# First scores directly behind the first queries in a fused attention and expert block

## The chip, the cores and the metric

The kernel runs on one core of a Trainium2 chip. The metric is the device time of one execution in microseconds, the median of several runs. A profile of one execution of the kernel before is at hand; all its times count from the start of its span.

## What is computed

The input x is 8 batches of 256 rows of 256 numbers, the context 8 batches of 120 rows of 192. First gated cross attention with 8 heads of 64, then a gated mixture of 8 experts (two per row) with a shared expert:

```
q = layernorm(x) @ Wq;  k = context @ Wk;  v = context @ Wv      (8 heads of 64)
attn = softmax(q k^T / 8)
x = x + tanh(g_xattn) * (attn v @ Wout + bout)
h = layernorm(x)
w = top 2 of softmax(h @ gate_w), divided by their sum
y = sum over e of w[e] * ((silu(h @ w_gate[e]) * (h @ w_up[e])) @ w_down[e])
x = x + tanh(g_ffn) * (y + (silu(h @ ws_gate) * (h @ ws_up)) @ ws_down)
```

## The kernel before, in words

All products but the router's are made in three passes. Each operand is split into a high part (a rounded copy, made by ScalarE) and a low part (what the copy leaves out, made mostly by VectorE as a subtraction, line 852), and high-high, high-low and low-high are added in PSUM (`product`, line 1293).

The attention goes batch by batch, two tiles of 128 rows each. Every engine has its own block of the program, with a function `step(b, odd, g)` that lists what the engine does in step b: parts of batch b (scores, maximum, exponentials, values), of batch b+1 (transposes of the normed rows, query projections), of batch b-1 (turning the probabilities, attention times values, output projection) and of b-2 (second layer norm, router). `over_batches` (line 355) calls it for steps 0 and 1, in a loop for 2 to 5, and for 6 to 8. An engine runs its list strictly in the order written. Semaphores tie the lists together: TensorE's scores wait for both low parts of the queries (`q_lo`), the turn of the probabilities (line 1339) for both normalised tiles from POOL (`norm_ready`), the low part of the values (`v_lo`) and, for batch 0, for the low parts of batch 1's queries (`q_lo` at 4).

Ahead of `over_batches` each engine has a prologue for batch 0. TensorE's is at lines 1472 to 1482: turns of the identity (`keep_busy(n, bank)`, n transposes of a constant that nobody reads), the context's transposes, `transposes(0)`, keys, both halves of the queries of batch 0, then `transposes(1)`, `values(0, 0)` and four more identity turns. Step 0 then has the scores of batch 0, the query projections of batch 1 and 26 identity turns (line 1461, through `begun_early`, which is true for batch 1 alone: its transposes stand in the prologue, and its queries go to banks of their own).

ScalarE's prologue (767 to 778) has the high parts of the matrices (`matrix_high(n)`: 0 queries, 1 keys, 2 values, 3 output), `transposed(1)` (high part of batch 1's transposed rows) and the tanh of the two gates. VectorE's (1030 to 1052) has the low parts (`matrix_low(n)`), `layer_norm(1)`, `transposed(1)`, and waits for the tanh and for the rows of batches 2 to 7 (`s_x`). POOL's (559 to 563) has `prepare(1)` (reciprocal standard deviations of batch 1), and then the product of the output bias with the gate's tanh; `add_bias(b)` (line 520) adds that to batch b's rows in step b. SP issues all input transfers at the start without waits: rows of batch 0, context, key weights, query weights, rows of batch 1, value weights, gates, output weights, bias, other rows, then expert weights.

Behind the attention come the 8 tiles of the shared expert, the routing, and the routed tiles, with their rows scattered and gathered through HBM.

Of the kernel before, what the change touches and what calls it, by code (L numbers as in the profile page):

```python
# [25 lines left out]
def build(nc, x, ctx_in, g_xattn, g_ffn, wq, wk, wv, wo, bout, gate_w, w_gate, w_up, w_down,  # L26
# [43 lines left out]
    with es:  # L70
# [254 lines left out]
        def has(n):  # L325

            return not isinstance(n, int) or 0 <= n < B
# [9 lines left out]
        def begun_early(b):  # L337

            return isinstance(b, int) and b == 1

        def query_banks(n):
            return (BC0, BD) if begun_early(n) else (BA0, BA1)

# [142 lines left out]
        def _(pool):  # L486
# [28 lines left out]
            def normalise(b, j):  # L515
                pool.wait_ge(rden_ready, QT * b + j + 1)
                nc.gpsimd.tensor_tensor(prob[:, j], prob[:, j], rden[:, j].unsqueeze(2).to_broadcast([P, HEADS, M]),  # L517
                                        ALU.mult).then_inc(norm_ready, 1)

            def add_bias(b):  # L520

                pool.wait_ge(xn_ready, b + 1)
                r = rows[:, bass.ds(b * QT, QT)]
                nc.gpsimd.tensor_tensor(r, r, bias[:].unsqueeze(1).to_broadcast([P, QT, H]),
                                        ALU.add).then_inc(biased, 1)

            def step(b, odd, g):
                if has(b - 2):
                    prepare2(b - 2)
                if has(b):  # L530
                    normalise(b, 0)
                if has(b - 2):
                    keep_rows(b - 2)
                if has(b + 2):
                    prepare(b + 2)
                if has(b):
                    normalise(b, 1)
                    add_bias(b)

            prepare(0)  # L540
# [16 lines left out]
                                    pattern=[[1, P]], channel_multiplier=-1).then_inc(const_ready, 1)  # L557

            prepare(1)
            pool.wait_ge(s_b, 16)  # L560
            pool.wait_ge(tanh_ready, 1)
            nc.gpsimd.tensor_scalar(bias[:], bias[:], tg[:, 0:1], None, ALU.mult).then_inc(bias_ready, 1)
            pool.wait_ge(bias_ready, 1)
            over_batches(pool, step)


# [78 lines left out]
        def _(act):  # L645
# [25 lines left out]
            def exp(b, j):  # L671

                act.wait_ge(max_ready, QT * b + j + 1)
                sc = SCORES[j][:, :, 0:4 * M].rearrange("p c (h k) -> p c h k", k=M)
                for h in range(HEADS):
                    i = nc.scalar.activation(prob[:, j, h], sc[:, h // 4, h % 4], ACT.Exp, bias=mx[:, j, h:h + 1],  # L676
                                             accum_out=den[:, j, h:h + 1])
                i.then_inc(exp_ready, 1)

            def values(b):  # L680
                act.wait_ge(v_done, b + 1)
                act.wait_ge(vz_zero, 1)
                v = vz[:, HI].rearrange("p (g a) (c d) -> p g (a c) d", a=2, c=2)[:, :, 0:4:3]
                nc.scalar.copy(v, BE[0:M].rearrange("p (g a d) -> p g a d", g=PAIRS, a=2)).then_inc(v_hi, 1)
# [46 lines left out]
            def step(b, odd, g):  # L731
                if has(b - 1):
                    turned(b - 1)
                if has(b + 1) and not begun_early(b + 1):
                    transposed(b + 1)
                if has(b):
                    exp(b, 0)
                if has(b - 1):
                    attended(b - 1, 0)
                    attended(b - 1, 1)  # L740
                if with_first_rows(b):
                    rows_high(0)
                if is_last(b):
                    act.wait_ge(biased, B)
                    silu(0, 0)
                if odd and more_context(g):
                    transposed_context(g + 1)
                if has(b):
                    exp(b, 1)
                    values(b)  # L750
                if has(b - 2):
                    keep_rows(b - 2)
                if has(b + 1):
                    projected(b + 1, 0)
                if has(b - 2):
                    normed(b - 2)
                if has(b + 1):
                    projected(b + 1, 1)
                if odd and more_context(g):
                    projected_keys(g + 1)  # L760

# [10 lines left out]
            projected(0, 0)  # L772
            projected(0, 1)
            matrix_high(2)
            transposed(1)
            matrix_high(3)
            act.wait_ge(s_g, 32)
            nc.scalar.activation(tg[:], gx[:], ACT.Tanh).then_inc(tanh_ready, 1)
            over_batches(act, step, shared_high)
            hidden_high(0, 0)  # L780
            rows_high(1)
# [67 lines left out]
        def _(dve):  # L849
# [132 lines left out]
            def step(b, odd, g):  # L982
                if has(b - 1):
                    turned(b - 1)
                if has(b):
                    maximum(b, 0)
                    maximum(b, 1)
                if has(b + 1) and not begun_early(b + 1):
                    transposed(b + 1)
                if has(b - 2):  # L990
                    layer_norm2(b - 2)
                if has(b):
                    denominator(b, 0)
                if has(b - 1):
                    attended(b - 1)
                if with_first_rows(b):
                    rows_low(0)
                if is_last(b):
                    hidden(0, 0)
                if odd and more_context(g):  # L1000
                    transposed_context(g + 1)
                if has(b + 2):
                    statistics(b + 2)
                if has(b):
                    denominator(b, 1)
                    values(b)
                if has(b + 1):
                    projected(b + 1, 0)
                if has(b + 1):
                    projected(b + 1, 1)  # L1010
                if odd and more_context(g):
                    projected_keys(g + 1, 0)
                if has(b - 1):
                    add(b - 1)
                if odd and more_context(g):
                    projected_keys(g + 1, 1)
                if has(b - 2) and not is_last(b):
                    logits(b - 2)
                if has(b - 1):
                    statistics2(b - 1)  # L1020
                if with_first_rows(b):
                    split_low(0, 0)
                if is_last(b):
                    hidden_low(0, 0)
                    rows_low(1)
                    split_low(0, 3)
                if has(b + 2):
                    layer_norm(b + 2)
# [14 lines left out]
            projected(0, 0)  # L1043
            projected(0, 1)
            layer_norm(1)
            matrix_low(2)
            transposed(1)
            matrix_low(3)
            dve.wait_ge(tanh_ready, 1)
            dve.wait_ge(s_x, 16)  # L1050

            dve.sem_inc(l_ready, 1)
            over_batches(dve, step)
            layer_norm2(B - 1)
# [210 lines left out]
        def _(pe):  # L1265
# [170 lines left out]
            def step(b, odd, g):  # L1436
                if has(b - 1):
                    turn(b - 1)
                if has(b):
                    scores(b, odd, g)  # L1440
                if has(b + 1) and not begun_early(b + 1):
                    transposes(b + 1)
                if is_last(b):

                    gate_up(0, 0)
                if has(b - 1):
                    attend(b - 1)
                if has(b) and has(b - 1):
                    values(b, odd)
                if with_first_rows(b):  # L1450
                    rows_in(0)
                if odd and more_context(g):
                    context_transposes(g + 1)
                if has(b + 1):
                    projections(b + 1, 0)
                if has(b - 2):
                    transposes2(b - 2)
                if has(b + 1):
                    projections(b + 1, 1)
                if begun_early(b + 1):  # L1460
                    keep_busy(26, BC1)
                if odd and more_context(g):
                    projected_keys(g + 1)
                if has(b - 1):
                    project_out(b - 1)
                if is_last(b):
                    rows_in(1)
                    gate_up(0, 1)
                if has(b - 2):
                    logits(b - 2)  # L1470

            keep_busy(12, BB0)
            context_transposes(0)
            keep_busy(5, BB0)
            transposes(0)
            keep_busy(3, BB0)
            projected_keys(0)
            projections(0, 0)
            projections(0, 1)
            transposes(1)  # L1480
            values(0, 0)
            keep_busy(4, BD)
            over_batches(pe, step)
            pe.wait_ge(l_ready, B)
            transposes2(B - 1)
# [78 lines left out]
```

## Time and profile before

| | |
|---|---|
| median of 3 runs | 466.13 us (463.56 to 467.25) |
| the profiled execution, its own time | 466.09 us |
| its span, first to last instruction | 464.2 us |
| TensorE's matmuls busy | 417.4 us (90% of the span) |
| VectorE busy | 322.9 us (70%) |
| ScalarE busy | 266.0 us (57%) |
| POOL busy | 228.9 us (49%) |

In the views PE is TensorE's matmuls, PEld its weight loads, DVE is VectorE, ACT is ScalarE, POOL is GpSimd and SP the queue of the transfers. An identity turn or a transpose shows as a MATMUL at its helper's line. Starts and durations are in microseconds. An instruction's duration runs to its end, and the next one on the engine can start a little before that.

### The profile page before, as it was taken

To read this page: it belongs to the slowest core of one execution; us is meant where nothing else is said; L and a number is where in the kernel's file an instruction comes from. 1 tells how busy PE (TensorE), PEld (TensorE's weight loads), DVE (VectorE), ACT (ScalarE), POOL (GpSimd) and SP (SyncE) were. 2 spreads that over 40 slices of the span, in tenths; PEclk is the share of its full clock that TensorE was granted. 3 is DMA by queue.
4 is the path that set the end of the run, shared out by engine and by line. 5 is a ranking of instruction groups with operands and counts; after the bars stand their busy time and mean duration, and the time that the engine had idled before them with its cause. 6 is when DMAs were issued, how large, how long until landed. Compare 5 with 4: busy or idle time off the path is not lost.

```text
span 464.2 us, 9656 instructions
## 1 busy us (share of the span) xinstructions
PE 417.4 (90%) x3356; PEld 404.6 (87%) x3356; DVE 322.9 (70%) x569; ACT 266.0 (57%) x611; POOL 228.9 (49%) x193
## 2 busy tenths in 40 slices
PE   7789989999989888999995998989898989989980
PEld 6779889989989878999995998989898989989980
DVE  5657678688686655886433697687887777776870
ACT  3466675765946864432323666666666667666550
POOL 6052342524505451127774267565655656765652
PEclk9999999999999999999997999999999999999997
DMA  7999500010000005777964233332332524333223
GB/s 201 329 350 274 144 1 25 2 38 23 0 23 25 1 23 185 275 240 250 295 226 123 62 52 49 62 52 39 45 70 35 82 35 67 61 47 43 28 23 34
DMA packets 44710, 45.72 MB, mean 98 GB/s; under 512 B 8764, under 2 KB 38396, under 8 KB 44668
## 3 DMA queue, kind: packets, MB, share of 16 engines
q1 hardware_dynamic: 37516, 35.83, 26.4%
q0 software_dynamic: 7152, 9.34, 12.3%
q8 instruction: 24, 0.39, 0.3%
q14 instruction: 18, 0.15, 0.1%
HBM read 26.21 MB, written 18.95 MB: 97 GB/s over the span
## 4 chain that ended last, share of the span: by engine, by line
PE 67%; DVE 10%; ACT 9%; issue 7%; DMA 2%; ACTq 1%; POOL 1%; DVEq 1%; POOLq 0%; SPq 0%
PE psum L1297 45%; PE psum L1507 14%; ACT prob L676 4%; PE psum L1405 2%; DVE pT L852 2%; PE psum L1352 1%; DMA xr<-in_L_xattn_Wk_dram 1%; ACT wgu L708 1%; PE psum L1390 1%; ACTq L311 1%; ACT wdn L708 1%; PE psum L1433 1%; PE psum L1274 1%; DVE stats L937 1%; POOL wgu L620 1%
## 5 line engine op out<-in xcount | busy, mean ns | idle before, releaser
L1297 PE MATMUL psum<-tx,wgu 128*128 128x256 f32 x960 | 122.7, 284 | 1.5 <-POOL wgu L620 0.8
L1297 PEld LDWEIGHTS psum<-tx,wgu 128*128 128x128 f32 x960 | 117.6, 191 | 2.0 <-POOL wgu L620 1.0
L1507 PE MATMUL psum<-wdn,hs 128*128 128x256 f32 x660 | 92.0, 287 | 4.8 <-issue 3.1
L1507 PEld LDWEIGHTS psum<-wdn,hs 128*128 128x128 f32 x660 | 83.5, 191 | 7.3 <-issue 6.9
L639 POOL DMA_INDIRECT out_dram<-ys,meta x39 | 64.7, 1658 | 41.2 <-DVE ys L1200 27.3
L719 ACT ACTIVATE hid<-psum 128x512 f32<-128x512 f32 (+1 forms) x62 | 34.1, 550 | 58.6 <-PE psum L1297 58.5
L972 DVE TENSOR_TENSOR psum<-hid,psum 128x512 f32<-128x512 f32 x48 | 33.3, 693 | 37.1 <-ACT hid L719 36.6
L517 POOL TENSOR_TENSOR prob<-prob,rden 128x960 f32<-128x960 f32 x16 | 28.6, 1791 | 53.1 <-DVE rden L907 52.8
L852 DVE TENSOR_TENSOR hs<-psum,hs 128x512 fp32r<-128x512 f32 (+1 forms) x62 | 38.8, 625 | 23.0 <-ACT hs L729 18.7
L676 ACT ACTIVATE prob<-psum,mx 128x120 f32<-128x120 f32 x128 | 44.4, 398 | 6.0 <-DVE mx L902 6.0
L852 DVE TENSOR_TENSOR wdn<-raw,wdn 128x512 fp32r<-128x512 f32 x46 | 46.4, 1008 | 0.5 <-ACT wdn L708 0.4
L620 POOL TENSOR_TENSOR wgu_other<-raw,wgu_other 128x1024 fp32r<-128x1024 f32 x12 | 31.8, 2648 | 22.7 <-ACT wgu_other L708 22.7
L729 ACT CAST hs<-psum 128x512 fp32r<-128x512 f32 x48 | 28.1, 585 | 23.2 <-DVE psum L972 23.2
L620 POOL TENSOR_TENSOR wgu<-raw,wgu 128x1024 fp32r<-128x1024 f32 x11 | 29.4, 2673 | 23.8 <-ACT wgu L708 23.8
L614 POOL DMA_INDIRECT xg<-xr,pos x32 | 31.0, 969 | 17.3 <-issue 16.7
L708 ACT CAST wdn<-raw 128x512 fp32r x46 | 28.6, 621 | 17.0 <-PE psum L1507 8.8
L708 ACT CAST wgu<-raw 128x1024 fp32r x34 | 35.4, 1049 | 2.3 <-issue 1.6
L676 ACT ACTIVATION_READ_ACCUMULATOR prob<-psum,mx 128x1 f32 x128 | 31.3, 245 | 0.0
L852 DVE TENSOR_TENSOR wgu<-raw,wgu 128x1024 fp32r<-128x1024 f32 x23 | 28.2, 1225 | 3.5 <-ACT wgu L708 1.6
L852 DVE TENSOR_TENSOR tx<-psum,tx 128x512 fp32r<-128x512 f32 (+1 forms) x31 | 19.3, 624 | 11.0 <-ACT tx L713 10.9
L1297 PE MATMUL psum<-xT,wq_s 128*128 128x256 f32 x192 | 26.5, 291 | 0.0
L689 ACT CAST pT<-psum 120x1024 fp32r<-120x1024 f32 x16 | 15.9, 1034 | 18.4 <-PE psum L1352 18.3
(183 smaller groups left out, 752.1 us busy)
## 6 DMA issues: line engine op xcount, KB each, us to landing
xg<-pad SPq DMA_DIRECT2D x19, 258.0 KB, 8.3
raw<-in_L_ffn_w_gate_dram SPq DMA_DIRECT2D x8, 512.0 KB, 5.0
raw<-in_L_ffn_w_up_dram SPq DMA_DIRECT2D x8, 512.0 KB, 6.2
raw<-in_L_ffn_w_down_dram SPq DMA_DIRECT2D x8, 512.0 KB, 7.9
xin<-xg SPq DMA_DIRECT2D x16, 256.0 KB, 2.7
out_dram<-rows SPq DMA_DIRECT2D x8, 256.0 KB, 2.1
ys<-out_dram SPq DMA_DIRECT2D x8, 256.0 KB, 2.7
out_dram<-ys SPq DMA_DIRECT2D x8, 256.0 KB, 3.3
```

Of the source, the lines that this page charges most:

```text
L517: nc.gpsimd.tensor_tensor(prob[:, j], prob[:, j], rden[:, j].unsqueeze(2).to_broadcast([P, HEADS, M]), ALU.mult).then_inc(norm_ready, 1)
L614: pool.indirect_dma_start(out=xg, out_offset=bass.IndirectOffsetOnAxis(ap=pos[:, k, j:j + 1], axis=0), in_=xr[k][:, j, :], in_offset=None) ...
L620: nc.gpsimd.tensor_tensor(group_split(g, LO, t), group_raw(e, g), f32(group_split(g, HI, t)), ALU.subtract).then_inc(w_lo[g], 1)
L639: pool.indirect_dma_start(out=out, out_offset=bass.IndirectOffsetOnAxis(ap=meta[:, t % METAS, j, 0:1].bitcast(U32), axis=0), in_=ys[:, t % ...
L676: i = nc.scalar.activation(prob[:, j, h], sc[:, h // 4, h % 4], ACT.Exp, bias=mx[:, j, h:h + 1], accum_out=den[:, j, h:h + 1])
L708: nc.scalar.copy(group_split(g, HI, t), group_raw(e, g)).then_inc(w_hi[g], 1)
L719: nc.scalar.activation(hid[:, h, 0:n], GATE[h][:, 0:n], ACT.Silu).then_inc(silu_ready, 1)
L729: nc.scalar.copy(flat(hs[h][:, HI]), UP[h]).then_inc(h_hi, 1)
L852: nc.vector.tensor_tensor(dst, src, hi, ALU.subtract).then_inc(done, 1)
L972: nc.vector.tensor_tensor(hid[:, h, 0:n] if narrow(t) else UP[h], hid[:, h, 0:n], UP[h][:, 0:n], ALU.mult) \
L1297: i = nc.tensor.matmul(dst, lhs(a, k), rhs(c, k), start=(n == 0 and u == 0), stop=(n == len(ks) - 1 and u == 2))
L1507: i = nc.tensor.matmul(YB[j], hs[h][:, a, m, j * P:(j + 1) * P], wdn[h][:, c, m], start=(h == 0 and m == 0 and u == 0), stop=(h == 1 and m ...
```

## The change

Only the order of work in the prologues and in step 0 is edited, and the number of identity turns; nothing is computed otherwise. On TensorE `transposes(1)` and `values(0, 0)` move from the prologue to behind the scores of step 0. On ScalarE `transposed(1)` moves between the two halves of batch 0's exponentials, the tanh behind `values(0)`, and `matrix_high(3)` behind batch 1's second query copy. On VectorE `matrix_low(2)` moves between the two maxima, `transposed(1)` and the wait for `s_x` behind the first denominator, `matrix_low(3)` and the wait for the tanh behind batch 1's query copies. On POOL the bias product moves behind the second normalisation of batch 0. The turns ahead of the steps go from 12, 5, 3 and 4 to 12, 9, 6 and 6, those in step 0 from 26 to 4, 8 and 8.

```diff
+        def is_first(b):
+            return isinstance(b, int) and b == 0
...
@@ POOL, step, and the prologue
                 if has(b):
                     normalise(b, 1)
+                    if is_first(b):
+                        pool.wait_ge(s_b, 16)
+                        pool.wait_ge(tanh_ready, 1)
+                        nc.gpsimd.tensor_scalar(bias[:], bias[:], tg[:, 0:1], None, ALU.mult).then_inc(bias_ready, 1)
+                        pool.wait_ge(bias_ready, 1)
                     add_bias(b)
...
             prepare(1)
-            pool.wait_ge(s_b, 16)
-            pool.wait_ge(tanh_ready, 1)
-            nc.gpsimd.tensor_scalar(bias[:], bias[:], tg[:, 0:1], None, ALU.mult).then_inc(bias_ready, 1)
-            pool.wait_ge(bias_ready, 1)
             over_batches(pool, step)
@@ ScalarE, step, and the prologue
                 if has(b):
                     exp(b, 0)
+                if is_first(b):
+                    transposed(1)
...
                 if has(b):
                     exp(b, 1)
                     values(b)
+                if is_first(b):
+                    act.wait_ge(s_g, 32)
+                    nc.scalar.activation(tg[:], gx[:], ACT.Tanh).then_inc(tanh_ready, 1)
...
                 if has(b + 1):
                     projected(b + 1, 1)
+                if is_first(b):
+                    matrix_high(3)
...
             matrix_high(2)
-            transposed(1)
-            matrix_high(3)
-            act.wait_ge(s_g, 32)
-            nc.scalar.activation(tg[:], gx[:], ACT.Tanh).then_inc(tanh_ready, 1)
             over_batches(act, step, shared_high)
@@ VectorE, step, and the prologue
                 if has(b):
                     maximum(b, 0)
+                    if is_first(b):
+                        matrix_low(2)
                     maximum(b, 1)
...
                 if has(b):
                     denominator(b, 0)
+                if is_first(b):
+                    transposed(1)
+                    dve.wait_ge(s_x, 16)
...
                 if has(b + 1):
                     projected(b + 1, 1)
+                if is_first(b):
+                    matrix_low(3)
+                    dve.wait_ge(tanh_ready, 1)
...
             layer_norm(1)
-            matrix_low(2)
-            transposed(1)
-            matrix_low(3)
-            dve.wait_ge(tanh_ready, 1)
-            dve.wait_ge(s_x, 16)
...
@@ TensorE, step, and the prologue
                 if has(b):
                     scores(b, odd, g)
+                if is_first(b):
+                    transposes(1)
+                    keep_busy(4, BD)
+                    values(0, 0)
+                    keep_busy(8, BD)
...
                 if begun_early(b + 1):
-                    keep_busy(26, BC1)
+                    keep_busy(8, BC1)
...
             context_transposes(0)
-            keep_busy(5, BB0)
+            keep_busy(9, BB0)
             transposes(0)
-            keep_busy(3, BB0)
+            keep_busy(6, BB0)
             projected_keys(0)
             projections(0, 0)
             projections(0, 1)
-            transposes(1)
-            values(0, 0)
-            keep_busy(4, BD)
+            keep_busy(6, BD)
             over_batches(pe, step)
```

## Rows read from the trace of the kernel before

**Rows 1.** The page's chain that ended last, shares of the span by engine.

```profile
PE 67%; DVE 10%; ACT 9%; issue 7%; DMA 2%; ACTq 1%; POOL 1%; DVEq 1%; POOLq 0%; SPq 0%
```

**Rows 2.** The same chain in order of time: start us, us, what ran.

```profile
1.86 5.67 DMA xr<-in_L_xattn_Wk_dram
...
20.51 0.73 DVE xn L874 x2
...
22.42 1.65 PE psum L1297 x6
...
25.90 1.17 DVE mx L902
...
27.09 3.58 ACT prob L676 x21
```

**Rows 3.** Timeline of TensorE: start us, us, instruction, [idle before <-its releaser].

```profile
1.64 2.82 PE L1281 MATMUL psum<-ident 128*128 128x128 f32 x12 [1.64 <-POOL ident L490]
...
7.56 1.12 PE L1274 MATMUL psum<-ident,xn 128*128 128x128 f32 x4 [0.91 <-DVE xn L874]
...
10.00 5.45 PE L1297 MATMUL psum<-cT,wk_s 96*128 96x240 f32 x24 [0.68 <-DVE wk_s L852]
15.24 3.99 PE L1297 MATMUL psum<-xT,wq_s 128*128 128x256 f32 x24
...
24.27 2.94 PE L1297 MATMUL psum<-kz,qT 128*128 128x240 f32 x24
27.05 2.98 PE L1297 MATMUL psum<-xT,wq_s 128*128 128x256 f32 x24
29.87 3.00 PE L1281 MATMUL psum<-ident 128*128 128x128 f32 x26
35.23 1.94 PE L1352 MATMUL psum<-ident,prob 128*120 128x128 f32 x16 [2.36 <-DVE qT L889]
...
48.60 2.94 PE L1297 MATMUL psum<-cT,wk_s 96*128 96x240 f32 x24 [0.61 <-ACT prob L676]
```

**Rows 4.** TensorE's products per half us: stretch, busy (count), clock, DMA share, GB/s.

```profile
17.00:17.50 0.50, 0.50 (x4) 1.00 1.18 253
17.50:18.00 0.50, 0.50 (x6) 1.00 1.10 224
```

**Rows 5.** Timeline of ScalarE.

```profile
21.99 0.58 ACT L653 CAST xT<-psum 128x512 fp32r<-128x512 f32 x1 [1.19 <-PE psum L1274]
22.48 1.05 ACT L649 CAST wo_s<-xr 128x1024 fp32r<-128x1024 f32 x1
...
32.48 0.68 ACT L684 CAST vz<-psum 120x512 fp32r<-120x512 f32 x1
32.95 1.20 ACT L661 ACTIVATE qT<-psum 128x512 fp32r<-128x512 f32 x2
```

**Rows 6.** Timeline of VectorE.

```profile
19.90 0.69 DVE L889 SCALAR_TENSOR_TENSOR qT<-psum,qT 128x512 fp32r<-128x512 f32 x1 [0.29 <-ACT qT L661]
...
21.15 1.22 DVE L852 TENSOR_TENSOR wv_s<-xr,wv_s 96x1024 fp32r<-96x1024 f32 x1
22.61 0.69 DVE L852 TENSOR_TENSOR xT<-psum,xT 128x512 fp32r<-128x512 f32 x1 [0.24 <-ACT xT L653]
23.56 1.23 DVE L852 TENSOR_TENSOR wo_s<-xr,wo_s 128x1024 fp32r<-128x1024 f32 x1 [0.26 <-ACT wo_s L649]
...
34.99 1.26 DVE L874 TENSOR_SCALAR xn<-rows,mv,rstd 128x256 f32<-128x256 f32 x1
...
37.37 2.36 DVE L852 TENSOR_TENSOR pT<-psum,pT 120x1024 fp32r<-120x1024 f32 x2 [0.79 <-ACT pT L689]
```

**Rows 7.** Timeline of POOL.

```profile
23.81 1.79 POOL L562 TENSOR_SCALAR bias<-bias,tg 128x256 f32<-128x256 f32 x1 [8.98 <-ACT tg L778]
...
33.09 1.79 POOL L517 TENSOR_TENSOR prob<-prob,rden 128x960 f32<-128x960 f32 x1
34.84 1.27 POOL L524 TENSOR_TENSOR rows<-rows,bias 128x512 f32<-128x512 f32 x1
```

## The prediction

> **What bounds the kernel now.** I read four views, from coarse to fine. The shares of the chain that ended last come first: TensorE carries 67% of it [rows 1], so an event shifted ahead of a stretch that TensorE fills shifts the end by the same amount. Next the same chain in order of time, over the first 36 us [rows 2]. Here TensorE does not rule. The chain is the key weights' transfer, then the key and query products, then a walk over all engines: the second batch's layer norm on VectorE (20.51), the value weights' low part (21.15 [rows 6]), the value product on TensorE (22.42), the first scores, their maximum (25.90) and sixteen exponentials (27.09). Then the four engines' timelines [rows 3, 5 to 7], to see what each has in front of the next step. TensorE's row at 35.23, the turn of the first probabilities, is the joint: before it TensorE stood 2.36 us, and behind it TensorE carries most of the chain. I call its start T = 35.23. Whatever T gains, less what the step right behind it loses, is the result; everything later follows relative to it. DMA has 2% of the chain, more than half of it the first transfer (5.67 us at 1.86), so hardly a transfer with a fixed time can swallow the shift.
>
> Last I read TensorE's rate. The granted clock reads 1.00 in every row, but the durations show two levels: 24 key products take 5.45 us at 10.00 and 2.94 at 48.60 [rows 3]. The count per half microsecond goes from 4 to 6 at about 17.5 [rows 4]. So I read the lower level (1.2 GHz) up to 17.5 and the upper (2.4 GHz) after. Before the rise the engine turned identities from 1.64, paused 0.91 at 7.56 and 0.68 at 10.00, and then multiplied without a pause.
>
> **The change part by part.** *Scores directly behind the queries.* Today TensorE does transposes(1), values(0, 0) and four turns between the queries and the scores; they wait on VectorE, and the scores start at 24.27. With these moved, the scores wait only for the low part of the queries, 19.90 + 0.69 = 20.59 [rows 6]; with 0.06 for the signal they start at 20.65, 3.62 earlier. The six turns put in (6 x 0.115, from 3.00 / 26, = 0.69 [rows 3]) end at about 19.9, inside that wait, and cost nothing.
>
> *What then follows.* The first maximum came 1.63 after the scores' start (25.90 against 24.27), so at 22.28; the exponentials 1.19 later, at 23.47. Eight take half of 32.48 - 27.09, 2.70 [rows 2, 5]: ScalarE is free at 26.17. matrix_low(2), 1.22, stands ahead of the second maximum on VectorE (23.4 to 24.6, the maximum to 25.8); cover is ScalarE's first eight exponentials up to 26.17, and without it the cost would be those 1.22. On ScalarE transposed(1) is now between the two halves: 0.48 until the next instruction (22.48 - 21.99), so the second half runs 26.65 to 29.35. values(0) takes 0.47 until the next (32.95 - 32.48), to 29.82; then comes the moved tanh. It had no idle and no table load in front of it before, but stood after a copy, not an exponential: it costs 0 to 0.2; I take 0.2, the first query copy starts at 30.0, and ScalarE is free for the second at 30.5.
>
> TensorE: transposes(1) and values hide below the exponentials, as do 4 + 8 turns (1.4 us). projections(1) wait for the second batch's low part, which now waits for the first denominator and ScalarE's copy: 26.17 + 0.62 (22.61 - 21.99) + 0.69 = 27.48. They take 2.98, so the second half is done at about 30.5, just as ScalarE is free. Copy 0.60, low part 0.69, signals 0.05: 31.85. In the before the turn followed the last low part by 0.15, so T becomes 32.0. POOL's second normalisation starts 0.4 after the last exponential (about 29.75) and takes 1.79 [rows 7], to 31.55: no longer the later one. The 26 turns cut to 8 lay in a pause; 8 x 0.115 = 0.9 from 30.5 to 31.4 still lie in one. The gain at T is 35.23 - 32.0 = 3.2 us.
>
> *Edits with no cost of their own.* matrix_high(3) on ScalarE takes 1.05 behind the last query copy (31.0 to 32.1), and its next work, the turned probabilities, comes only at T + 1.1. project_out(0), which wants these weights, comes only behind the second keys at 48.60. The wait for the later rows (s_x) was passed before 25.90 and is asked now at about 27.4. SP's queue is not edited. On POOL the bias product (1.79) moves behind the second normalisation; only add_bias(0) and the next batch's work are queued behind it, and the sum that needs it comes behind project_out(0). The waits that move along (for the gates, the bias and the tanh) are passed at once: POOL had all of them at 23.81. The longer turns of the prologue, 5 to 9 and 3 to 6: at 2.82 / 12 = 0.235 the four fill 0.94 of a pause of 0.91, the three 0.7 of 0.68. Cost 0 to 0.1; I take 0, since the pauses include the last turn's drain.
>
> *What the step behind T loses.* VectorE must now do matrix_low(3) (1.23, 32.1 to 33.3) and layer_norm(2) before the probabilities' low part, which before started at T + 2.14 (37.37). With 0.74 for the norm this is 34.05 = T + 2.05: no loss, the lower end. But the row at 34.99 shows the norm's first half at 1.26 us while POOL's add ran (34.84 + 1.27 = 36.11) [rows 6, 7]; it ended only when POOL did. After the change POOL multiplies the bias 31.55 to 33.35 and adds it until 34.6, right over the norm, which then ends at about 35.0 = T + 3.0: 0.9 lost, and scores' maximum and exponentials of batch 1 pass this on. The nearest row says held, but the norm may slip in between POOL's two instructions, so I take 0.7 of 0 to 0.9.
>
> The Trainium skill (GPSIMD Engine Reference, Key points) says that GpSimd shares its SBUF interfaces with VectorE and names two sorts of VectorE work that contend: two-port modes, and instructions with two SBUF inputs. By the second, matrix_low(3) too would be held by POOL; the row at 23.56 does not show it: 1.23 beside the bias product, and 1.22 for the value weights with POOL idle.
>
> **Sum.** 3.2 - 0.7 = 2.5 us. The profiled execution has a span of 464.2 and a time of 466.09, the 1.9 between them untouched; 466.09 - 2.5 = 463.6. The median before is 466.13, within 0.04, so the forecast stands for it too. A measurement here tells about 1% (4.7 us) from no change, so this is a gain inside that.
>
> **Rivals.** *A, TensorE rises earlier.* The added turns close both pauses, so the engine is busy from 1.64 on. If it reaches the upper level by 10.00, keys take 2.94 instead of 5.45, 2.5 less, and queries 2.98 instead of 3.99, 1.0 less. The copies of the keys on ScalarE and VectorE, which stand ahead of those of the queries, do not get faster, so of 2.5 to 3.5 I take 3.0 more: 460.6. For it: the pauses are the only breaks. Against: the turns from 1.64 ran without a pause to 6.65 (7.56 - 0.91), all at the lower rate, and nothing rose. A later rise between 10 and 17 gives part of it.
> The Trainium skill (TensorE: Matmul & The Clock Gate, Part 1) says the throttled state is the default and activity releases it; by that rule A is the outcome, so far not borne out by the turns of this trace.
>
> *B, the gain is eaten on VectorE.* If POOL holds matrix_low(3) as well as the norm, the low part ends at 34.6 + 1.23 and the norm at about 36.6 = T + 4.6, against T + 2.14: 2.4 lost, 0.8 gained, 465.3. For it: three engines' work now meets just at T. Against: the row at 23.56.
>
> *C, slower: TensorE falls back.* The filler ahead of T drops from 26 turns to 8. If the engine falls to its lower level there, the next stretch costs what 10.00 to 17.5 cost: about 34 products in 7.5 us that take 34 x 0.123 = 4.2 at the upper level, 3.3 more. 463.6 + 3.3 = 466.9, slower by 0.8; it decides once more than some 25 products run low. Against: the pauses that I work out are under 0.8 us, and the 2.36 before 35.23 left the turns at 0.12 each.
>
> **Chances.** Forecast 0.47, A 0.28, B 0.17, C 0.08. The forecast's own range is 462.7 (nothing lost behind T and a little less in front) to 464.6. The range goes from 459.8, past A, to 466.6, past B and half of C. Faster by over 1% means under 461.5: four fifths of A and a tenth of the forecast, 0.27. Slower by over 1%, over 470.8, would need C twice, 0.04. Within: 0.69.
>
> **What would show it.** Right: scores at 20.6, turn near 32.0, low parts of the probabilities near T + 3, each later step of the chain about 2.5 earlier, the rise near 17.5. A would show keys in under 4 us. B would show a row of wo_s over 2 us. C would show more than 0.2 per turn or product behind T. The forecast is wrong if T moves by 3 and the end does not.

## The result, and the profile after

The changed kernel takes 460.17 us (median of 4, 459.87 to 460.76) against 465.68 for the kernel before in the same comparison: a ratio of 0.9886, 95% interval 0.9844 to 0.9928. Two further comparisons, below, gave 0.985 (0.979 to 0.9909) and 0.9842 (0.9804 to 0.9881). Executions more than 1.5% above the fastest of their kernel in a comparison are left out of the medians, spreads and ratios given here and below. So the change saves between 5.5 and 7 us, where the forecast was 2.5. The forecast itself, 463.6, is 3.4 too slow; the measured time lies inside the range, next to the number of rival A (460.6), because the range was drawn past A.

The chain's shares by engine are hardly different from [rows 1]:

```profile
PE 69%; DVE 10%; ACT 9%; issue 6%; DMA 2%; ACTq 1%; POOL 1%; POOLq 0%; DVEq 0%; SPq 0%
```

The chain of the changed kernel in order of time (start us, us, what ran) answers to [rows 2]:

```profile
1.86 5.10 DMA xr<-in_L_xattn_Wk_dram
...
9.43 5.77 PE psum L1306 x48
...
18.84 1.17 DVE mx L909
...
20.03 2.85 ACT prob L680 x16
...
23.39 0.70 DVE xT L859
...
24.13 3.11 PE psum L1306 x24
...
29.97 1.71 DVE xn L881 x2
31.68 2.28 DVE pT L859 x2
```

The layer norm, the value weights and the value product are gone from it; of the 16 exponentials one batch of 8 remains (x16 counts each of them twice, with the reading of its sum), then the copy of batch 1's rows and its query products, as worked out. New at its end is the norm of 1.71 us on VectorE in front of the turned probabilities. TensorE's timeline after answers to [rows 3]:

```profile
4.96 1.15 PE L1290 MATMUL psum<-ident 128*128 128x128 f32 x9
...
9.43 2.93 PE L1306 MATMUL psum<-cT,wk_s 96*128 96x240 f32 x24 [0.96 <-DVE wk_s L859]
12.21 2.99 PE L1306 MATMUL psum<-xT,wq_s 128*128 128x256 f32 x24
...
17.18 2.96 PE L1306 MATMUL psum<-kz,qT 128*128 128x240 f32 x24 [1.34 <-DVE qT L896]
...
28.73 1.94 PE L1361 MATMUL psum<-ident,prob 128*120 128x128 f32 x16 [0.63 <-DVE qT L896]
...
34.09 0.63 PE L1283 MATMUL psum<-ident,xn 128*128 128x128 f32 x4 [0.73 <-DVE pT L859]
...
54.78 0.66 PE L1283 MATMUL psum<-ident,xn 128*128 128x128 f32 x4 [1.26 <-DVE pT L859]
```

The keys take 2.93 in place of 5.45, the scores start at 17.18 (24.27 before), the first turn T is 28.73 (35.23). The nine identity turns at 4.96 take 1.15, some 0.13 each, where the twelve at 1.64 take 0.235 each [rows 3]. The twelve turns and the context's transposes in front of them are the same instructions in both kernels, so in this execution TensorE reached its upper level ahead of the first instruction that the change touches there, the sixth of those nine turns. The added turns cannot have brought that about here. That is the question the experiments start from.

On VectorE and POOL the collision behind T stands as predicted; these are VectorE's rows, then POOL's, of the changed kernel (compare [rows 6, 7]):

```profile
28.82 1.23 DVE L859 TENSOR_TENSOR wo_s<-xr,wo_s 128x1024 fp32r<-128x1024 f32 x1 [0.24 <-ACT wo_s L653]
29.97 1.71 DVE L881 TENSOR_SCALAR xn<-rows,mv,rstd 128x256 f32<-128x256 f32 x2
31.60 2.34 DVE L859 TENSOR_TENSOR pT<-psum,pT 120x1024 fp32r<-120x1024 f32 x2
```

```profile
28.19 0.94 POOL L544 TENSOR_SCALAR bias<-bias,tg 128x256 f32<-128x256 f32 x1
29.21 1.99 POOL L527 TENSOR_TENSOR rows<-rows,bias 128x512 f32<-128x512 f32 x1
```

The low part of the probabilities starts 2.87 after T (31.60 - 28.73), 2.14 before.

### The profile page after: what moved, and what is told of

Same layout as the page of the kernel before. It is cut to its first block, busy times and chain, and to the rows that moved or that the text cites. A ratio compares the mean times of both kernels' runs of the same rounds, so it can differ in the third digit from the quotient of the medians.

```text
span 458.1 us, 9663 instructions
## 1 busy us (share of the span) xinstructions
PE 412.8 (90%) x3359; PEld 400.2 (87%) x3359; DVE 323.1 (71%) x569; ACT 266.0 (58%) x611; POOL 228.3 (50%) x193
## 4 chain that ended last, share of the span: by engine, by line
PE 69%; DVE 10%; ACT 9%; issue 6%; DMA 2%; ACTq 1%; POOL 1%; POOLq 0%; DVEq 0%; SPq 0%
PE psum L1306 46%; PE psum L1519 15%; ACT prob L680 3%; DVE pT L859 2%; PE psum L1414 2%; DMA xr<-in_L_xattn_Wk_dram 1%; PE psum L1399 1%; ACT wdn L712 1%; PE psum L1361 1%; ACTq L311 1%; ACT wgu L712 1%; PE psum L1442 1%; PE psum L1283 1%; DVE stats L944 1%; POOL wgu L624 1%
## 5 line engine op out<-in xcount | busy, mean ns | idle before, releaser
L693 ACT CAST pT<-psum 120x1024 fp32r<-120x1024 f32 x16 | 15.9, 1034 | 17.3 <-PE psum L1361 17.3
```

## The experiments

There are twelve, in three groups. A small table at the end puts most of their traces side by side.

**Is it the turns, the order, or chance?** Four kernels: both unchanged, and each half of the change alone. The first is the kernel before, a second time.

> The kernel before, unchanged, for a second look at when TensorE's products go from about 0.22 to 0.12 us each. Theory 1 (the added identity turns close the pauses at 7.56 and 10.00, and that lets the engine rise early): the rise is near 17.5 again, 24 key products take 5.4 us, 466 us. Theory 2 (the moment of the rise differs from execution to execution, whatever the added turns: in the changed kernel's trace it lies near 4.7, ahead of the first added turn): the rise can lie anywhere from 4.5 to 17.5, and times spread from 463 to 467.

Measured: 466.95 us, median of 10 (464.85 to 470.29); the kernel before beside it 467.42 (462.5 to 469.36). In its trace the turns at 5.20 already speed up, yet the keys are slow. TensorE's timeline, then its windows (stretch, length, busy (count), granted clock, DMA share, GB/s):

```profile
5.20 0.94 PE L1281 MATMUL psum<-ident 128*128 128x128 f32 x5
7.39 0.66 PE L1274 MATMUL psum<-ident,xn 128*128 128x128 f32 x4 [1.24 <-DVE xn L874]
...
9.07 5.43 PE L1297 MATMUL psum<-cT,wk_s 96*128 96x240 f32 x24 [0.70 <-DVE wk_s L852]
```

```profile
8.50:9.00 0.50, 0.00 (x0) 1.00 0.89 197
9.00:9.50 0.50, 0.43 (x2) 0.58 0.70 140
9.50:10.00 0.50, 0.50 (x4) 0.50 0.44 89
...
15.50:16.00 0.50, 0.50 (x5) 0.59 1.11 350
16.00:17.00 1.00, 1.00 (x11) 1.00 1.14 322
```

The engine rose near 5.7, paused 1.24 and 0.70, fell to the lower level (clock 0.50, 1.2 GHz) at about 9.1 and came back near 15.9. So both theories are short of it: the rise does come early in the old kernel, as theory 2 has it, but then it is lost over the pauses, which theory 1 blames.

The second is the kernel before with the prologue's turns raised.

```diff
-            keep_busy(5, BB0)
+            keep_busy(9, BB0)
...
-            keep_busy(3, BB0)
+            keep_busy(6, BB0)
```

> The kernel before with only the prologue's identity turns raised, 5 to 9 and 3 to 6; the order stays. Theory 1: the rise comes by 10.00, keys in 2.9 us, about 463.0 us in all executions. Theory 2: as the kernel before, with its spread, 463 to 467; the two added groups alone move the middle by less than 1 us.

Measured: 466.49 us, median of 10 (464.2 to 467.77), ratio 0.9987 (0.9949 to 1.0026): no gain, against theory 1. But the trace shows the fast keys, and where their 3 us went:

```profile
9.72 2.92 PE L1297 MATMUL psum<-cT,wk_s 96*128 96x240 f32 x24 [1.15 <-DVE wk_s L852]
...
18.11 1.11 PE L1274 MATMUL psum<-ident,xn 128*128 128x128 f32 x4 [2.61 <-DVE xn L874]
...
22.66 4.02 PE L1297 MATMUL psum<-kz,qT 128*128 128x240 f32 x24
...
34.70 3.20 PE L1352 MATMUL psum<-ident,prob 128*120 128x128 f32 x16 [2.34 <-DVE qT L889]
```

```profile
16.00:17.00 1.00, 0.00 (x0) 1.00 1.16 301
17.00:18.00 1.00, 0.00 (x0) 1.00 1.11 266
18.00:19.00 1.00, 0.90 (x4) 0.56 1.07 330
19.00:20.00 1.00, 0.98 (x4) 0.50 1.07 326
...
35.00:36.00 1.00, 1.00 (x8) 0.59 1.10 266
36.00:37.00 1.00, 1.00 (x6) 0.50 1.11 273
```

The queries were done at 15.5, but the old order has nothing to give TensorE until the second batch's norm at 18.11. It stood 2.61 us, fell, and made the transposes, the values and the scores up to 24.9 at half rate; it fell again at 35.2, half a microsecond after the pause of 2.34 in front of the row at 34.70.

The third is the new order with the old prologue's turns.

```diff
-            keep_busy(9, BB0)
+            keep_busy(5, BB0)
...
-            keep_busy(6, BB0)
+            keep_busy(3, BB0)
```

> The changed kernel with the prologue's turns put back, 9 to 5 and 6 to 3; the new order stays. Theory 1: the rise near 17.5, scores near 20.6, turn of the first probabilities near 32, about 463.5 us. Theory 2: the order alone carries its own 2.5 us in each state: 460.5 when the rise is early, 463.5 when it is late, and the executions spread as those of the kernel before do.

Measured: 461.15 us, median of 4 (459.78 to 464.09), ratio 0.9857 (0.9794 to 0.992). The profiled execution had fast keys in spite of pauses of 1.43 and 1.37, and took 459.78; the others reach up to 464.09. The fourth is the changed kernel a second time.

> The changed kernel, unchanged, for a second look. Theory 1: the rise before 10.00 again and every time within 459.5 to 461. Theory 2: the rise can be late here too, with keys in 5.4 us and a time near 463.5.

Measured: 460.98 us, median of 4 (460.11 to 463.48), ratio 0.985 (0.979 to 0.9909). In its trace the nine turns ran at the lower rate nearly to their end:

```profile
5.47 2.13 PE L1290 MATMUL psum<-ident 128*128 128x128 f32 x9
```

The rise came only near 7.6, 3 us later than in the first, still ahead of the keys (2.93), and the first turn of the probabilities is at 28.98. Five turns at that rate would have been over by 6.7 (5.47 + 1.27, what five took in the kernel before), so here the added turns were what kept the engine busy up to the rise. The moment of the rise moves from execution to execution, and early keys are not enough: the old order threw them away in the trace above.

**Pauses and collisions.** Next, the old order with its two long pauses filled by more turns.

```diff
             projections(0, 1)
+            keep_busy(18, BD)
             transposes(1)
...
-                    keep_busy(26, BC1)
+                    keep_busy(44, BC1)
```

> The kernel before, its order kept, with 18 more identity turns between the queries and transposes(1) and 44 in place of 26 ahead of the turn of the first probabilities, so that TensorE's pauses of 2.1 to 2.6 us there are filled. Theory 3 (the old order's long pauses let TensorE fall back to the lower level in some executions, as in the trace with the raised prologue turns, at 18.11 and at 34.70; that is a good part of what the change saves): no product or turn between 16 and 40 at the lower rate, the times lose their upper half and come to about 463 to 465. Rival (the falls are not what separates the two kernels, only the order's own 2.5 us does): times as the kernel before in this call, 466 to 468, since the turns add work and no step starts earlier.

Measured: 464.98 us, median of 10 (462.85 to 466.47), ratio 0.9955 (0.9923 to 0.9987). Turns that nobody reads make the kernel before faster by some 2 us, and the times above 467 are gone. In its trace the engine fell once in the first 40 us, at 8.9, over the prologue's pauses of 1.30 and 1.08, with keys at 5.44. The mean granted clock of its executions is 0.978 to 0.986 with a median of 0.986, that of the kernel before beside it 0.971 to 0.990 with a median of 0.978. Theory 3 holds for the old order.

Then the changed kernel without its turns in and ahead of step 0.

```diff
-            keep_busy(6, BD)
...
-                    keep_busy(4, BD)
...
-                    keep_busy(8, BD)
...
-                if begun_early(b + 1):
-                    keep_busy(8, BC1)
```

> The changed kernel without its turns in and ahead of step 0 (6, 4, 8 and 8 taken out); the prologue's 12, 9 and 6 stay. TensorE's longest pauses become about 2.0 us ahead of the scores and 1.5 to 1.7 around the query projections of batch 1. Theory 3: falls come back in some executions, times up to 464 to 467. Rival: the pauses are shorter than the 2.3 of the kernel before and nothing falls: 460 to 461, the turns are idle work.

Measured: 460.93 us, median of 4 (460.28 to 461.84), ratio 0.9883 (0.9819 to 0.9948). TensorE's timeline shows the bare pauses, and no product slower for them:

```profile
17.09 2.96 PE L1306 MATMUL psum<-kz,qT 128*128 128x240 f32 x24 [1.97 <-DVE qT L896]
...
24.04 3.08 PE L1306 MATMUL psum<-xT,wq_s 128*128 128x256 f32 x24 [1.31 <-DVE xT L859]
...
28.63 1.93 PE L1361 MATMUL psum<-ident,prob 128*120 128x128 f32 x16 [1.51 <-DVE qT L896]
```

So here the rival held: in the new order, pauses of up to 1.97 between blocks of products left the level alone in the profiled execution, and the times (460.28 to 461.84) lie within those of the changed kernel on other chips (459.69 to 463.48). Step 0's turns look spare; the changed kernel was not run beside this one.

Two kernels then take the collision behind T apart. In the first the tanh goes back behind `matrix_high(2)` in ScalarE's prologue, and the bias product ahead of POOL's steps.

```diff
             matrix_high(2)
+            act.wait_ge(s_g, 32)
+            nc.scalar.activation(tg[:], gx[:], ACT.Tanh).then_inc(tanh_ready, 1)
             over_batches(act, step, shared_high)
...
             prepare(1)
+            pool.wait_ge(s_b, 16)
+            pool.wait_ge(tanh_ready, 1)
+            nc.gpsimd.tensor_scalar(bias[:], bias[:], tg[:, 0:1], None, ALU.mult).then_inc(bias_ready, 1)
+            pool.wait_ge(bias_ready, 1)
             over_batches(pool, step)
```

> The changed kernel with the tanh and the bias product back in the prologue; POOL's bias sum then starts one product (0.94 us) earlier, beside matrix_low(3) and not beside layer_norm(2). Theory (the collision of POOL's sum with VectorE's norm costs 0.6 us behind the first turn): the norm's first half takes 0.4 us, the probabilities' low part starts 2.1 to 2.3 after the turn in place of 2.9, 0.6 us less than the changed kernel in the same state. Rival (the shift is absorbed later): the low part earlier, the end the same.

Measured: 460.27 us, median of 4 (460.01 to 460.64), ratio 0.9862 (0.9799 to 0.9926). VectorE's rows, then POOL's:

```profile
28.73 1.68 DVE L857 TENSOR_TENSOR wo_s<-xr,wo_s 128x1024 fp32r<-128x1024 f32 x1 [0.24 <-ACT wo_s L652]
30.33 0.73 DVE L879 TENSOR_SCALAR xn<-rows,mv,rstd 128x256 f32<-128x256 f32 x2
30.98 2.34 DVE L857 TENSOR_TENSOR pT<-psum,pT 120x1024 fp32r<-120x1024 f32 x2
```

```profile
28.05 1.28 POOL L527 TENSOR_TENSOR rows<-rows,bias 128x512 f32<-128x512 f32 x1
```

The norm is back at 0.73 and the low part starts 2.35 after the turn at 28.63; matrix_low(3) is held instead, 1.68 for 1.23, as it now starts while POOL's sum runs. Locally 0.5 is won; at the end of the kernel it is not seen (the last part says where it goes). The next one also takes the output weights away from there.

```diff
-                if is_first(b):
-                    matrix_high(3)
...
             matrix_high(2)
+            matrix_high(3)
...
+                    if is_first(b):
+                        matrix_low(2)
                     maximum(b, 0)
                     if is_first(b):
-                        matrix_low(2)
+                        matrix_low(3)
                     maximum(b, 1)
...
                 if is_first(b):
-                    matrix_low(3)
                     dve.wait_ge(tanh_ready, 1)
```

> As the run before this one, and the output weights back out of VectorE's and ScalarE's way: matrix_high(3) in ScalarE's prologue, matrix_low(2) ahead of the first maximum and matrix_low(3) between the two maxima. VectorE then has only the norm between the queries and the turned probabilities. Theory: low part 2.1 after the turn, the turn itself at most 0.1 later, 0.6 to 0.7 us less than the changed kernel in the same state, about 459.5. Rival (matrix_low(2), 1.2 us, delays the first maximum, for which VectorE had 1.06 us of idle): the turn comes 0.2 to 0.5 later and eats half of it.

Measured: 460.87 us, median of 4 (458.72 to 461.04), ratio 0.986 (0.9792 to 0.9929). The low part starts 2.14 after the turn, as in the kernel before, and the scores are no further from the turn (11.54 against 11.55). In this execution the first weights came late and the keys began at 9.95, 0.5 later than in the changed kernel's first trace.

**The two halves side by side.** The last group runs on one chip. The old order with every pause filled has the diffs of the second and the fifth run together.

> The old order with every pause of its start filled: the prologue's turns 9 and 6 as in the changed kernel, 18 ahead of transposes(1), 44 ahead of the first turn of the probabilities. Theory 4 (two separate things: the turns keep TensorE at the upper level, worth about 3 us in the keys and more where it fell later; the order alone brings the first turn 2.5 us nearer to the end of the queries): keys in 2.9 us, no lower rate after the rise, 16.0 us from the end of the queries to the first turn as before, about 462.5 us, 2 above the changed kernel. Rival (the clock is all): as the changed kernel, within 1 us.

Measured: 463.06 us, median of 6 (462.49 to 464.06), ratio 0.9899 (0.9861 to 0.9937), with the kernel before at 467.58. In the first 40 us of the profiled execution the engine still fell once, at 11.7, in the middle of the keys, after pauses of 1.00 and 1.27:

```profile
9.73 3.63 PE L1297 MATMUL psum<-cT,wk_s 96*128 96x240 f32 x24 [1.27 <-DVE wk_s L852]
13.16 3.92 PE L1297 MATMUL psum<-xT,wq_s 128*128 128x256 f32 x24
...
33.06 1.93 PE L1352 MATMUL psum<-ident,prob 128*120 128x128 f32 x16 [0.39 <-DVE qT L889]
```

From the queries' end to the turn it is 15.98 as expected. The next two are kernels from above with more executions: the order alone, and the changed kernel.

> The new order with the old prologue's turns (5 and 3) again, with more executions. Theory 4: keys at the lower rate in some executions and not in others, so the times spread over about 3 us, 460 to 464, with a median above the changed kernel's by about 1. Rival (the added prologue turns do nothing): median and spread as the changed kernel's.

Measured: 462.67 us, median of 6 (461.81 to 465.36), ratio 0.9894 (0.9851 to 0.9937). This profiled execution is the state that the prediction assumed, slow keys and the new order:

```profile
10.31 5.45 PE L1306 MATMUL psum<-cT,wk_s 96*128 96x240 f32 x24 [1.01 <-DVE wk_s L859]
15.56 3.90 PE L1306 MATMUL psum<-xT,wq_s 128*128 128x256 f32 x24
...
20.87 2.97 PE L1306 MATMUL psum<-kz,qT 128*128 128x240 f32 x24 [0.76 <-DVE qT L896]
...
32.42 1.93 PE L1361 MATMUL psum<-ident,prob 128*120 128x128 f32 x16 [0.63 <-DVE qT L896]
```

> The changed kernel a third time, beside the others on one chip. Theory 4: keys at the upper rate, first turn near 29, most executions between 459.8 and 461. Rival (no effect of the turns): spread as the run with 5 and 3 turns.

Measured: 460.59 us, median of 6 (459.69 to 461.3), ratio 0.9842 (0.9804 to 0.9881): 2.1 below the order alone, and without its upper tail. The last is the version with nothing in the way behind T, again.

> The version with tanh, bias product and output weights moved out of the way of the first turn, with more executions. Theory (0.6 us saved behind the first turn reaches the end): median 0.5 to 0.7 below the changed kernel's. Rival (it is absorbed, or lost in the 1 us by which the later stages differ between executions): no difference above 0.3.

Measured: 460.45 us, median of 6 (459.2 to 463.26), ratio 0.9839 (0.98 to 0.9878). No difference from the changed kernel that can be told, so the rival holds, and no version here beats the changed kernel by a measured amount. Its profiled execution had late key weights, a pause of 2.22, a fall at 11.2 and keys at 4.88, which shows that 9 and 6 turns do not always cover.

Side by side, us; the turn's distance from the end of the queries, from the scores' start, and from T to the transposes of the fourth batch (the row at 54.78 above), and from there to the end of the span:

| trace | keys | queries end | T | T - queries' end | T - scores | fourth batch - T | rest |
|---|---|---|---|---|---|---|---|
| before | 5.45 | 19.23 | 35.23 | 16.00 | 10.96 | 25.44 | 403.5 |
| before, second | 5.43 | 18.03 | 34.04 | 16.01 | 10.97 | 25.43 | 403.5 |
| turns alone | 2.92 | 15.49 | 34.70 | 19.21 | 12.04 | 26.79 | 404.3 |
| old order, filled | 5.44 | 18.15 | 34.23 | 16.08 | 10.96 | 25.43 | 403.8 |
| old order, all turns | 3.63 | 17.08 | 33.06 | 15.98 | 10.96 | 25.35 | 403.4 |
| changed | 2.93 | 15.20 | 28.73 | 13.53 | 11.55 | 26.05 | 403.3 |
| changed, third | 2.94 | 15.73 | 29.27 | 13.54 | 11.54 | 26.15 | 403.4 |
| order alone, second | 5.45 | 19.46 | 32.42 | 12.96 | 11.55 | 26.16 | 404.6 |
| output weights early | 2.94 | 16.43 | 29.46 | 13.03 | 11.54 | 25.34 | 404.3 |

## Why the prediction was right or wrong

**The new order's walk to T: right.** The prediction had the scores start 1.42 after the queries' end, and the turn 11.35 after the scores. In the order alone with slow keys it is 1.41 and 11.55. T at 32.0 was forecast with keys at 10.00; it came at 32.42 with keys at 10.31. The 0.2 over is half ahead of batch 1's query products (they start 6.95 after the scores, 6.83 worked out: 27.48 - 20.65) and half in these products (3.09 for 2.98). The gain from the queries' end to T is 16.00 - 12.96 = 3.0, against 3.2.

**The loss behind T: right.** From T to the fourth batch it is 26.05 to 26.16 in the six traces of the new order that keep the collision (three of the changed kernel, two of the order alone, the one with few turns), and 25.35 to 25.44 in the old order where nothing fell behind T: 0.6 to 0.8, around the 0.7 taken. The mechanism is shown too: with the bias product moved away it is 25.54, with the output weights also away 25.34 and 25.44. One thing came out by luck: POOL was to take 1.79 for the product and 1.27 for the sum, 3.06; it took 0.94 and 1.99, 2.93, as it was the sum and not the product that was held by the weights' low part. The weights' low part itself was not held in the changed kernel (1.23), as the row at 23.56 had it, so rival B did not happen.

**TensorE's level: the step that failed.** The forecast took the rise "near 17.5" from the one trace of the kernel before as a property of the kernel, and held rival A to be little borne out because "the turns from 1.64 ran without a pause to 6.65 (7.56 - 0.91), all at the lower rate, and nothing rose". Over all fourteen traces, whose first instructions on TensorE are the same, the rise comes between 4.4 and 7.7 in twelve and near 17.5 in two. Of the five traces with 5 and 3 turns two are those two late ones, two rose early and fell again over the pauses, and one had keys at 2.93. Of the nine with 9 and 6 turns all had risen by 7.7; seven had keys at 2.92 to 2.94, and the two others fell over pauses. So the added turns do what rival A wanted of them. They keep the level across the pauses, and in two traces they may have brought the rise as well: in the changed kernel's second it came at the end of the nine turns, and with the output weights early the nine took 1.83 from 5.30, with the rise in the seventh; five would have ended just before it. Two traces do not show which of the two counts for more. The rule of the Trainium skill cited there (TensorE: Matmul & The Clock Gate, Part 1), that activity releases the throttle, agrees with twelve of the traces, where the level rose ahead of any product, with turns and transposes alone behind it; in the two late ones the same work up to 6.65 raised nothing. A's price was 3.0; measured, between the changed kernel and the order alone with slow keys, T is 32.42 - 0.31 - (29.27 + 0.03) = 2.8 earlier, with both brought to keys at 10.00.

**Rival C had the right mechanism on the wrong kernel.** A fall at a pause between the queries and the scores, and one just behind the pause at the turn, does happen in the old order, in one of its three traces whose pauses there are not filled (18.1 and 35.2). There it costs 19.21 - 16.01 = 3.2 ahead of T, of which some 0.6 is the wait for the keys' copies that fast keys bring (13.53 against 12.96 in the new order), and another 1.4 behind T (26.79 - 25.43). The new order has those pauses shorter or broken up, and none of its nine traces shows a fall between 18.5 and 40. So the change took away pauses at which the old order could fall; the prediction feared that it would add falls.

**The sum.** On one chip: before 467.58; order alone 462.67; old order with all turns 463.06; changed 460.59. The turns and fillings in the old order give 4.5, the order with slow or mixed keys 4.9, both 7.0. Between the two kernels with all turns (463.06 and 460.59) the order is worth 2.5, the forecast's number, but the agreement is partly luck. In the traces the stretch from the queries' end to the fourth batch is shorter by 2.3 where both have slow keys (16.00 + 25.44 against 12.96 + 26.16), and by 1.6 between the two with all turns (15.98 + 25.35 against 13.54 + 26.15), where fast keys leave the new order a wait for the keys' copies; what those two executions differ by beyond that is mostly the fall in the old order's keys (queries' end 17.08 against 15.73). By this estimate some 2 are the order's, and 4.5 or more are what pauses that are filled or gone do to TensorE's level. That it is the level in the executions without a profile too is borne out by their mean granted clocks: before 0.967 to 0.986 (median 0.978), order alone 0.976 to 0.983 (0.98), old order with all turns 0.982 to 0.989 (0.986), changed 0.983 to 0.989 (0.986). A late first rise is not in these means, as the last section explains. The first comparison's 5.5 rests on four executions of a kernel that spreads from 462.5 to 470.73.

Where the 0.5 to 0.7 saved behind T in the last versions goes can be followed further down the traces, to the first routed tile. These are TensorE's rows there in the changed kernel, then in the one with the bias product moved back:

```profile
246.63 1.12 PE L1414 MATMUL psum<-ident,xin 128*128 128x128 f32 x4 [5.09 <-DMA meta<-xg]
...
250.11 3.16 PE L1306 MATMUL psum<-tx,wgu_other 128*128 128x256 f32 x24
```

```profile
246.03 1.11 PE L1412 MATMUL psum<-ident,xin 128*128 128x128 f32 x4 [5.17 <-DMA meta<-xg]
...
249.50 4.07 PE L1304 MATMUL psum<-tx,wgu_other 128*128 128x256 f32 x24
```

The saving lives up to this tile: 0.60, of which 0.1 is T's. In all fourteen traces TensorE falls in the pause of some 5 us in front of it, and when it rises again differs: the level came back at 250.4 in the first and at 251.9 in the second, and the 24 products took 3.16 and 4.07. Over all traces they take 3.00 to 4.07, a spread larger than the saving. Together with that pause they also make up 0.95 of the 1.7 by which the rest of the kernel differs between the two traces of the order alone (4.96 and 3.30 in the first, where the rest is 402.9; 5.19 and 4.02 in the second, 404.6). Whether the saving is lost there in the other executions is not shown.

What stays open is what sets the moment of the rise in one execution, and why a pause of 2.36 left the level alone in the first trace while 1.24 and 0.70 did not in the second.

## What to carry to other kernels

Put the next work of a starved engine right behind what it depends on, and count the pauses that this removes as well as the steps: here TensorE's level, kept by shorter or filled pauses, was worth more (some 4.5 us) than the shorter path (some 2). A rate that is read in one trace near the start of a kernel belongs to that execution; look at a second trace of the same kernel before a sum is built on it. When two halves of a change both look useful, run each alone: either half moves the time by a different amount than it does on top of the other.

## What the runs showed of the hardware that was not expected

The granted clock read 1.00 over the first 17 us of the kernel before, where keys took 5.45; with the same 5.43 it read 0.50 in the second execution, where the engine had risen and fallen first. At the start of a trace the column shows the lower level only once a change of level has been recorded, so the durations must be read beside it.

A fall need not come in the pause: in the old order with all turns it came at 11.7, two microseconds after the products had begun again.

VectorE and POOL hold each other both ways. The bias product took 1.79 in [rows 7], where it started behind matrix_low(3), and 0.94 in the changed kernel, where it started ahead of it. POOL's sum took 1.99 in the changed kernel, started behind matrix_low(3), and 1.28 where it started first; then matrix_low(3) took 1.68. Mostly the one that starts second waits, but not always: in the changed kernel matrix_low(3) began 0.3 before the bias product's recorded end and took its usual 1.23. The rule of the Trainium skill weighed above (GPSIMD Engine Reference, Key points), that instructions with two SBUF inputs contend too, is borne out by these rows. In the row at 23.56 it was POOL that paid, where the prediction did not look.
